# Two-layer graph network on one core: row maxima put back in natural order by one-hot products on TensorE instead of scattered stores

### What does this kernel compute?

```python
h = jnp.maximum(_layernorm(x), 0.0)
x = x + attention(h, adj, W, b, a_s, a_r)   # H = h@W.T+b; softmax over neighbours of
                                            # leaky_relu(s_i + r_j); att @ H
h = jnp.maximum(_layernorm(x), 0.0)         # x is now x1
h = h @ weight
p = jnp.maximum(adj @ h + bias, 0.0)
out[i] = max over j with adj[i, j] != 0 of p[j]      # finfo.min where adj[i, j] == 0
x = x + out
```

### What was edited?

The maxima of a ranked tile are no longer scattered. For each tile, ScalarE builds one-hot matrices (ranked row against natural row, a bank of 512 natural rows at a time, as relu(1 - 2*(column - row)^2)), and TensorE multiplies them with the tile's results and adds the products up in PSUM: a tile of a group of n tiles takes n products of 128x128x128 in float32. When the last tile of a group has been added, VectorE finishes each bank (`final`): it takes the maximum with the row's own p (first two groups), which is loaded in natural order in place of one gather per tile, and adds x1, loaded in natural order too; ScalarE's queue stores the bank with a plain DMA. x1 now travels with y: the scatter to `y_table` writes rows of 2*D, the gathers from it use doubled indices, and the separate stores of x1 to `x1_ranked` are gone. The buffers of results take the place of the records, of which there are now 12, each held until its scatter to `y_table` has landed.

```diff
-C_SLOTS = [k + (q < DENSE_FROM) for q, k in enumerate(A_SLOTS)]
+C_SLOTS = list(A_SLOTS)
...
+HOT = 12
+BANKS = [(g, a + u, min(BATCH, n - u)) for g, (a, n, _) in enumerate(GROUPS) for u in range(0, n, BATCH)]
...
-        x1_ranked = nc.dram_tensor("x1_ranked", [NR, P, D], F32).ap()
-        y_table = nc.dram_tensor("y_table", [N + 1, D], F32).ap()
+        y_table = nc.dram_tensor("y_table", [N + 1, 2 * D], F32).ap()
...
-                    sp.wait_ge(s_rec, 16 * sum(m for _, m, _ in GROUPS[:g - 1]))
+                    sp.wait_ge(s_rec, 16 * sum(m for _, m, _ in GROUPS[:g]))
...
-            for m in range(RECORDS):
-                sp.wait_ge(s_tin[m], 32 * len(range(m, NR, RECORDS)))
-            sp.dma_start(x1_all, x1_ranked.rearrange("q p d -> p q d")).then_inc(s_x1in, 16)
...
-                        column = LIST + j if j < A_SLOTS[q] else OWN1
-                        slot = srec_u[g][:, i, column:column + 1]
+                        slot = srec_u[g][:, i, LIST + j:LIST + j + 1]
-            def store_out(n):
-                g, i, _ = RANKED[ranked_tile(n)]
-                pool.wait_ge(s_max, n + 1)
-                pool.indirect_dma_start(out, bass.IndirectOffsetOnAxis(srec_u[g][:, i, ROW:ROW + 1], 0),
-                                        results[:, n % RESULTS, :], None).then_inc(
-                                            s_result[n % RESULTS], 16)
             for n in range(NC):
                 if n == HUB_AT:
                     pool.wait_ge(s_segin, 16)
                 gather_p(n)
-                if n >= 3 and segment_tile(n - 3) is None:
-                    store_out(n - 3)
...
                 if q >= RECORDS:
-                    act.wait_ge(s_tin[q % RECORDS], 32 * (q // RECORDS))
+                    act.wait_ge(s_result[(q - RECORDS) % RESULTS], 16 * ((q - RECORDS) // RESULTS + 1))
...
-                act.dma_start(x1_ranked[q, :, :], trec[:, q % RECORDS, 0:D]).then_inc(s_tin[q % RECORDS], 16)
...
+            def load_bank(b):
+                g, t, u = BANKS[b]
+                if b >= 2:
+                    act.wait_ge(s_final, b - 1)
+                act.dma_start(x1_in[b % 2][:, 0:u, :], y_table[t * P + 1:(t + u) * P + 1, D:2 * D].rearrange(
+                    "(u p) d -> p u d", p=P)).then_inc(s_yin[b % 2], 16)
+                if g < 2:
+                    act.dma_start(own_in[b % 2][:, 0:u, :], p_table[t * P + 1:(t + u) * P + 1, :].rearrange(
+                        "(u p) d -> p u d", p=P)).then_inc(s_yin[b % 2], 16)
+            def store_bank(b):
+                _, t, u = BANKS[b]
+                act.wait_ge(s_final, b + 1)
+                act.dma_start(out[t * P:(t + u) * P, :].rearrange("(u p) d -> p u d", p=P),
+                              turned_out[b % 2][:, 0:u, :]).then_inc(s_bankout[b % 2], 16)
+            def square_hot(c):
+                q, b = HOTS[c]
...
+                if c >= HOT:
+                    act.wait_ge(s_turnedout, c - HOT + 1)
+                act.activation(hot[:, c % HOT, 0:width], hub_iota[:, 0:width], ACT.Square,
+                               bias=hot_row[:, hot_column(g, i, b):hot_column(g, i, b) + 1]).then_inc(s_square, 1)
+            def finish_hot(c):
...
+                act.wait_ge(s_square, NR + c + 1)
+                act.activation(hot[:, c % HOT, 0:width], hot[:, c % HOT, 0:width], ACT.Relu, scale=-2.0,
+                               bias=ones_row[:, 0:1]).then_inc(s_hot, 1)
+            act.wait_ge(s_ptable, 1)
+            load_bank(0)
+            load_bank(1)
+            act.wait_ge(s_constants, 2)
+            square_hot(0)
+            for n in range(NC):
+                if segment_tile(n) is None:
+                    for b in range(GROUP_BANKS[RANKED[ranked_tile(n)][0]]):
+                        c = turned(n, b)
+                        if c + 1 < len(HOTS):
+                            square_hot(c + 1)
+                        finish_hot(c)
+                for b in stores_behind(n):
+                    store_bank(b)
+                    if b + 2 < len(BANKS):
+                        load_bank(b + 2)
...
+            def turn_back(n):
...
+                pe.wait_ge(s_max, n + 1)
+                for j, b in enumerate(banks):
+                    c = turned(n, j)
+                    pe.wait_ge(s_hot, c + 1)
+                    for u in range(BANKS[b][2]):
+                        last = pe.matmul(psO[b % len(psO)][:, u * D:(u + 1) * D], hot[:, c % HOT, u * P:(u + 1) * P],
+                                         results[:, n % RESULTS, :], start=False, stop=True, skip_group_check=True)
+                    last.then_inc(s_turnedout, 1)
...
             def best_of(n):
...
-                        dve.wait_ge(s_result[n % RESULTS], stored_by(n - RESULTS))
+                        g = RANKED[ranked_tile(n - RESULTS)][0]
+                        dve.wait_ge(s_turnedout, turned(n - RESULTS, GROUP_BANKS[g]))
...
-                    dve.tensor_tensor(result, row, x1_all[:, q, :], ALU.add)
...
+            def final(b):
+                g, t, u = BANKS[b]
+                to, psum = turned_out[b % 2], psO[b % len(psO)]
+                dve.wait_ge(s_turnedout, turned(GROUP_LAST[g], b - BANK_FIRST[g]) + 1)
+                dve.wait_ge(s_yin[b % 2], bank_loads(b))
+                if b >= 2:
+                    dve.wait_ge(s_bankout[b % 2], 16 * (b // 2))
...
+                for j in range(u):
+                    best = to[:, j, :] if g < 2 else psum[:, j * D:(j + 1) * D]
+                    dve.scalar_tensor_tensor(to[:, j, :], best, none_col[:, t + j:t + j + 1], x1_in[b % 2][:, j, :],
+                                             ALU.add, ALU.add)
+                dve.drain().then_inc(s_final, 1)
```

More of the change, by code:

```diff
@@ L38 @@
 NR = len(RANKED)
+FIRST = [sum(n for _, n, _ in GROUPS[:g]) for g in range(NG)]
 STREAM = [t for a, n, _ in GROUPS for t in range(a, a + n)] + [0]
@@ L161, in ranked_tile, with position, turned, hot_column @@
     return n if n < HUB_AT else n - HUB_TILES
-def stored_by(n):
-    y_rows = len(range(n % RESULTS, NR, RESULTS))
-    return 16 * (y_rows + len([i for i in range(n + 1) if i % RESULTS == n % RESULTS and segment_tile(i) is None]))
+def position(q):
+    return q if q < HUB_AT else q + HUB_TILES
+NONE = -2.0 ** 100
+HOT = 12
+BANKS = [(g, a + u, min(BATCH, n - u)) for g, (a, n, _) in enumerate(GROUPS) for u in range(0, n, BATCH)]
+BANK_FIRST = [[g for g, _, _ in BANKS].index(g) for g in range(NG)]
+GROUP_BANKS = [len([1 for h, _, _ in BANKS if h == g]) for g in range(NG)]
+GROUP_LAST = [position(FIRST[g] + n - 1) for g, (_, n, _) in enumerate(GROUPS)]
+def turned(n, bank):
+    return sum(GROUP_BANKS[RANKED[ranked_tile(i)][0]] for i in range(n) if segment_tile(i) is None) + bank
+def hot_column(g, i, bank):
+    return sum(GROUP_BANKS[h] * GROUPS[h][1] for h in range(g)) + i * GROUP_BANKS[g] + bank
+def finals_behind(n):
+    return [b for b, (g, _, _) in enumerate(BANKS) if min(GROUP_LAST[g] + 1 + b - BANK_FIRST[g], NC - 1) == n]
+def stores_behind(n):
+    return [b for b, (g, _, _) in enumerate(BANKS) if min(GROUP_LAST[g] + 3 + b - BANK_FIRST[g], NC - 1) == n]
+def bank_loads(b):
+    return 16 * BATCHES // 2 + 16 * sum(2 if BANKS[c][0] < 2 else 1 for c in range(b % 2, b + 1, 2))
 def sums_behind(step):
@@ L361, in build @@
         s_rows = [sem(f"s_rows{i}") for i in range(BUFS)]
-        s_tin = [sem(f"s_tin{i}") for i in range(RECORDS)]
+        s_tin = [sem(f"s_tin{i}") for i in range(RESULTS)]
         s_raw, s_shift, s_square = (sem(n) for n in ("s_raw", "s_shift", "s_square"))
@@ L373, in build @@
         s_split = sem("s_split")
-        s_pscat = [sem(f"s_pscat{i}") for i in range(BUFS)]
+        s_pscat = sem("s_pscat")
         s_rT, s_rTsb, s_rrow = sem("s_rT"), sem("s_rTsb"), sem("s_rrow")
@@ L389, in build @@
                                                                        "s_segin"))
-        s_lowst, s_x1in = sem("s_lowst"), sem("s_x1in")
-        s_best = [sem(f"s_best{i}") for i in range(HUB_TILES)]
+        s_lowst, s_doubled = sem("s_lowst"), sem("s_doubled")
+        s_hot, s_turnedout, s_final = (sem(n) for n in ("s_hot", "s_turnedout", "s_final"))
+        s_bankout = [sem(f"s_bankout{i}") for i in range(2)]
+        s_best = sem("s_best")
         s_max, s_prefill, s_hubmax, s_hubout, s_hubdone = (
@@ L532, in _ @@
             sp.wait_ge(s_hubdone, 16)
-            for n in range(NC - RESULTS, NC):
-                sp.wait_ge(s_result[n % RESULTS], stored_by(n))
+            for i in range(2):
+                sp.wait_ge(s_bankout[i], 16 * len(range(i, len(BANKS), 2)))
             with sp.If(general(sp) > 0):
@@ L665, in _ @@
             pool.wait_ge(s_ptable, 1)
-            for m in range(BUFS):
-                pool.wait_ge(s_pscat[m], 16 * (len(Y_SLOTS) // BUFS))
+            pool.wait_ge(s_doubled, 2)
+            pool.wait_ge(s_pscat, 16 * len(Y_SLOTS))
             def gather_p(n):
@@ L817, in tile_rows @@
                 for q in AT_STEP[n - 2]:
```

(75 more changed lines are left out.)

82 lines of the change are left out of this document (50 added, 32 removed).

### Where does the old version spend its time?

One profiled execution on the slowest core, in us unless ns is written; L12 is line 12 of the kernel. 1 busy time (PEld: TensorE's weight loads), 2 busy tenths in 40 slices (PEclk: granted clock), 3 DMA queues, 4 the chain that ended last, 5 costly groups with the idle time before them and its releaser, 6 DMA issues.

```text
span 2748.3 us, 18970 instructions
## 1 busy us (share of the span) xinstructions
PE 970.1 (35%) x4522; PEld 543.8 (20%) x4522; DVE 1425.4 (52%) x3294; ACT 451.8 (16%) x1516; POOL 1554.6 (57%) x1587
## 2 busy tenths in 40 slices
PE   3764155525145536523657996800000000000000
PEld 1441034313123313322623442300000000000000
DVE  6888667856344634535265552526545554341131
ACT  1631135402123303532410000000000000000000
POOL 0002745462665454667454554667777777747776
PEclk8987577867576767755868997955555555555555
DMA  9999757888575879832441221151232212111221
GB/s 355 405 382 400 207 180 282 323 199 346 178 292 191 311 266 388 316 86 56 120 121 52 74 77 36 46 132 53 59 66 56 55 47 47 44 35 53 55 57 39
DMA packets 155027, 445.50 MB, mean 162 GB/s; under 512 B 34066, under 2 KB 80965, under 8 KB 122014
## 3 DMA queue, kind: packets, MB, share of 16 engines
q1 hardware_dynamic: 80478, 311.93, 30.0%
q0 software_dynamic: 52256, 112.54, 17.0%
q10 hardware_dynamic: 22176, 19.77, 2.3%
HBM read 406.16 MB, written 37.94 MB: 162 GB/s over the span
## 4 chain that ended last, share of the span: by engine, by line
POOL 20%; issue 18%; DVE 16%; another core or an unknown queue 15%; PE 13%; DVEq 9%; DMA 3%; SPq 3%; ACT 2%; ACTq 0%; POOLq 0%
POOL rec_all L683 10%; PE psV L1115 9%; POOL ring L683 8%; DVE words L1243 2%; DMA a_buf<-in_adj 2%; DVEq L1242 2%; PE psV L942 2%; POOL out L689 2%; DVE words L1234 2%; DVE words L1238 2%; DVEq L1237 2%; SPq L412 2%; PE psH L998 1%; DVE rec_all L1267 1%
## 5 line engine op out<-in xcount | busy, mean ns | idle before, releaser
L611 POOL DMA_INDIRECT ring<-h_table,srec x512 | 498.7, 974 | 296.2 <-issue 188.8
L683 POOL DMA_INDIRECT rec_all<-p_table,srec x350 | 354.8, 1014 | 113.0 <-issue 108.5
L942 PE MATMUL psV<-a_buf,bit_ident 128*128 128x512 bf16 x1024 | 314.9, 472 | 233.7 <-DMA a_buf<-in_adj 157.4
L1125 PE MATMUL psH<-ones_row,flag_col 128*1 128x1 f32 x2 | 0.2, 163 | 745.8 <-issue 745.8
L683 POOL DMA_INDIRECT ring<-p_table,srec x189 | 190.8, 1009 | 59.4 <-issue 59.4
L646 POOL DMA_INDIRECT ring<-y_table,srec x193 | 187.5, 972 | 62.5 <-issue 61.9
L998 PE MATMUL psH<-ring,ident 128*128 128x128 f32 x1024 | 165.7, 326 | 142.5 <-issue 51.0
L1115 PE MATMUL psV<-rec_all,a_buf 128*128 128x512 bf16 x888 | 201.2, 382 | 18.7 <-issue 17.9
L942 PEld LDWEIGHTS psV<-a_buf,bit_ident 128*128 128x128 bf16 x1024 | 114.9, 115 | 416.6 <-issue 278.0
L1353 DVE TENSOR_REDUCE squares<-rec_all 128x128 f32<-128x768 f32 (+14 forms) x51 | 81.2, 1592 | 223.4 <-DMA rec_all<-p_table,srec 169.3
L998 PEld LDWEIGHTS psH<-ring,ident 128*128 128x128 f32 x1024 | 158.0, 239 | 153.2 <-issue 140.4
(11 more groups left out here) (232 smaller groups left out, 2133.9 us busy)
## 6 DMA issues: line engine op xcount, KB each, us to landing
a_buf<-in_adj SPq DMA_DIRECT2D x256, 1024.0 KB
ring<-h_table,srec POOLq DMA_INDIRECT x512
trec<-records ACTq DMA_DIRECT2D x63, 128.5 KB
packed<-wbuf ACTq DMA_DIRECT2D x28, 256.0 KB
a_buf<-packed SPq DMA_DIRECT2D x7, 1024.0 KB
rec_all<-p_table,srec POOLq DMA_INDIRECT x350
h_table<-stage POOLq DMA_DIRECT2D x16, 258.0 KB, 7.7
a_buf<-r_row SPq DMA_DIRECT2D x1, 4096.0 KB
```

The costliest lines, as they stand in the source:

```text
L611: pool.indirect_dma_start(ring[:, A_AT[q] + j, :], None, h_table, bass.IndirectOffsetOnAxis(srec_u[g][:, i, LIST + j:LIST + j + 1], 0)).th ...
L683: pool.indirect_dma_start(ring[:, at + j, 0:D] if at < RING else side[:, at - RING + j, :], None, p_table, bass.IndirectOffsetOnAxis(slot, ...
L942: last = pe.matmul(psV[n % 2][:, h * BANK:(h + 1) * BANK].rearrange("p (g n) -> p g n", n=P), bit_ident[:, k, :], rows[:, :, k, :], start= ...
```

### How long did it take before?

| | |
|---|---|
| median of 3 runs | 2755.49 us (2755.38 to 2760.54) |
| profiled execution | 2759.53 us, span 2748.3 us |
| PE busy | 970.1 us (35%) |
| DVE busy | 1425.4 us (52%) |
| ACT busy | 451.8 us (16%) |
| POOL busy | 1554.6 us (57%) |
| mean granted TensorE clock | 0.667 |

### Faster or slower?

Run time went up by 0.73%.

| | before | after |
|---|---|---|
| median of 10 runs | 2758.01 us (2751.77 to 2765.83) | 2778.36 us (2770.45 to 2786.63) |
| profiled execution's span | 2748.3 us | 2771.8 us |
| last pass begins | 1804.6 us | 1805.4 us |
| end of GpSimd's last instruction | 2733.3 us | 2716.0 us |
| from there to the end | 15.0 us | 55.8 us |

The change makes the kernel slower: the ratio is 1.0073, 95% interval 1.0054 to 1.0091. The stages ahead of the last pass take the same time in both, so all of the loss lies in the last pass.

The account below looks back on a forecast made before the run. The prediction took GpSimd, issuing indirect gathers one after another, to bound the last stage: 2755 - 150 (work removed) + 15 (TensorE lag) + 27 (end) = 2647 us; it predicted 2648 us, with 8 in 10 between 2615 and 2685.

Parts of the forecast that it names:

- GpSimd bounds the pass, and the change frees it of 150 us: Last stage: 63 output scatters (113.6 us with waits) and 27 own-row gathers (36 us) leave GpSimd's path, together 150 us.
- A product costs 0.24 or 0.46 us, so TensorE keeps up with GpSimd and ends about 15 us behind: Last tiles: TensorE's float32 products, at fast or slow clock, end level with GpSimd or some 35 us behind; 15 us taken.
- ScalarE's two passes run ahead: Last stage: ScalarE's passes over 512 columns, estimated 0.65 us each, near 5 us a tile, stay ahead.
- The end costs 15 + 27 = 42 us more: After the last maximum: 15 us TensorE lag, then products, four bank sums, a load and a store, 27 us more.
- The other side: New waits of DVE on TensorE and ScalarE on scattered records stall GpSimd over 110 us, about 2770 us; slower: 0.08.
- The early stages keep their time: Stages before the last: only slightly different record traffic, for which nothing was counted.

### Why was the prediction wrong?

The forecast was 2648 us, faster; the kernel measured 2778.36 us against 2758.01, slower by 0.7%.

**Main cause.** In the last pass GpSimd issues a gather every 1.25 us, and while it does so without a break, TensorE gets only about 0.73 instructions per us started, however short they are. The change puts 4132 instructions (2066 products' records and as many loads) on TensorE in just that pass. Result and one-hot buffers are therefore freed late, VectorE waits for TensorE, and GpSimd waits for VectorE: 163 us that had not been there, against 181 us of GpSimd's work that the change took away. So GpSimd's last instruction ends only 17 us earlier, and the part behind it is 41 us longer. Four facts show the cause:

- In 90 us beside 73 back-to-back gathers TensorE put through 66 instructions and was busy 14% of the time; in 60 us at the end of the kernel, with nine gathers in all, it put through 878.
- A stream of 150 products that wait for nothing and that nothing waits for, put into the kernel before at the start of this pass, took 322 us; with a 0.22 us fill by GpSimd after each gather, which sets the gathers 1.44 us apart, it took 36 us.
- The changed kernel with that fill, which only adds work to the engine that bounds the pass, took 2703.57 us, 0.9799 of the kernel before and about 2.7% less than the change alone by the two ratios (1.0073 to 0.9799). GpSimd no longer waited for VectorE at all.
- The changed kernel with the one-hot banks multiplied in 522 instructions instead of 4132 (operands exchanged and cut to bfloat16, so that the output is not the kernel's) took 0.9698 of the kernel before. Here the columns through the array are fewer too; with the operands exchanged alone, so the same columns in a quarter of the instructions, it was 0.9882.

Point by point:

- *GpSimd bounds the pass, and the change frees it of 150 us.* Right: 114 us for the scatters and 35 for the 27 gathers. Another 32 us came off because a gather took 1.26 us in place of 1.31, 181 us in all; but that came with GpSimd's pauses, for in the run with 522 instructions, where most of the pauses were gone, a gather took 1.31 us again.
- *A product costs 0.24 or 0.46 us, so TensorE keeps up with GpSimd and ends about 15 us behind.* This is the step that failed. The price of a product is right (0.37 us each in the first tile, 0.27 us later, where the products follow one another without gaps), but it is not what limits TensorE there. I read it around 750 us of the kernel before, where GpSimd had 6 instructions in 20 us. The same trace had the warning, at the end of the pass ahead: 29 TensorE instructions beside 24 gathers and scatters in 30 us (0.97 per us), against 941 beside 60 in a stretch of 100 us just ahead. Windows of the kernel before (start:end, length, busy time and instructions of PE, PEld, DVE, ACT, POOL, granted clock, DMA share, GB/s):

```profile
740.00:760.00 20.00, 10.31 (x59) 9.10 (x60) 3.88 (x14) 0.60 (x3) 4.85 (x6) 0.66 0.26 85
1540.00:1640.00 100.00, 100.00 (x471) 46.17 (x470) 59.63 (x201) 3.17 (x5) 57.37 (x60) 1.00 0.23 68
1650.00:1680.00 30.00, 7.75 (x15) 1.45 (x14) 1.82 (x8) 0.00 (x0) 22.62 (x24) 0.52 0.23 52
```

  GpSimd's 60 instructions in 100 us stand 1.67 us apart on average, the 24 in 30 us 1.25 us. In the 100 us they come in short runs 1.25 us apart with pauses of some 3 us between, and TensorE is busy all the time: pauses are enough, with no fill by GpSimd. In the third stretch TensorE's timeline has single products behind gaps of 2.2 and 2.9 us that end in nothing but "issue":

```profile
1669.46 0.58 PE L1115 MATMUL psV<-wbuf,a_buf 128*128 128x512 bf16 x1 [2.92 <-issue]
1672.26 0.58 PE L1115 MATMUL psV<-wbuf,a_buf 128*128 128x512 bf16 x1 [2.22 <-issue]
```

- *ScalarE's two passes run ahead.* Right up to the last tiles: 0.71 us each for the 0.65 estimated. Cutting them to one column, 0.29 us each, left the kernel at 1.0059 of the one before.
- *The end costs 15 + 27 = 42 us more.* The number came out, by luck: the time behind GpSimd's last instruction went from 15.0 to 55.8 us, 41 us more. The forecast meant 15 us of lag on TensorE and then one tile of products, four sums, a load and a store. What fills it is work that TensorE's stalls had pushed behind: from 2702 to 2762 us ScalarE is busy nearly all the time (96 passes, 58.3 of 60 us, as many as the one-hots of twelve tiles take), so it paces the last tiles. With spaced gathers the part behind GpSimd's last instruction was 28.5 us, 13.5 more than before.
- *The other side: VectorE waiting for a free result buffer chains the engines until GpSimd stalls for over 110 us, about 2770 us.* I named it and gave it 0.08. It is what happened, with 163 us of stalls; ScalarE's waits in the first stage, which I named with it, cost nothing. The waits followed from the size of TensorE's rate, which I had not measured beside the gathers.
- *The early stages keep their time.* Right: the pass begins at 1805.4 us, before at 1804.6.

What stays open is which part of the chip the gathers and the instruction issue share. The rows give its size, as an estimate. In the changed kernel the slow issue outlasts a run of gathers by about 0.15 us for each gather of the run: 17.9 us behind 119 of them, 8.8 behind 58, 3.9 behind 24. And in the kernel before the gathers themselves slow down after some 170 to 200 without a long pause, from one every 1.25 us to one every 1.40 us (191 of GpSimd's instructions in the 240 us from 1810 us on, 200 in the 280 us from 2090 us on):

```profile
1850.14 0.94 POOL L683 DMA_INDIRECT rec_all<-p_table,srec  x1 [0.30 <-issue]
...
2690.19 1.10 POOL L683 DMA_INDIRECT rec_all<-p_table,srec  x1 [0.30 <-issue]
```

Both fit one thing that is taken for 1.40 us by each gather: gathers that come every 1.25 us leave a backlog of 0.15 us each, and gathers every 1.44 us leave none. That is argued from these rows; no run tried a spacing between, and none tells what the thing is. Whether the loading of instructions has a part in it, or the profiler's recording, was not tried.

### What carries over to other kernels?

An idle engine's price for new work has to be read from a stretch in which the other engines do what they will do beside it; here that meant counting TensorE instructions per us beside a row of back-to-back gathers, 0.73 in place of 5 to 15. Where products must run beside gathers, make them few and wide, or leave a small gap between gathers: 0.2 us more per gather made the changed kernel about 75 us faster (2778 to 2704 us), though GpSimd was the engine that bounds the pass. An engine whose idle time is all "issue", in gaps that differ by equal steps, was here not short of work, and the length of its instructions was not its limit (14% busy).

### What did the runs show of the hardware?

- TensorE's issue beside gathers every 1.25 us falls to about 0.7 instructions per us, in gaps of 1.03, 1.73, 2.43 and 3.13 us, so steps of 0.70 us; at a gather every 1.44 us it is at least 5.1 per us (461 in 90 us, with work not always at hand). Loads and products, float32 and bfloat16 alike are slow. ScalarE showed gaps of 1.46 us at the same rhythm. Where between the two intervals the change lies was not tried; the estimate above puts it near 1.40 us.
- It doesn't set in at once: in the stream of products that waited for nothing, 88 ran in 22 us first. It outlasts the gathers, by 3.9 to 17.9 us on TensorE in the changed kernel, the longer the run of gathers was, and by 25 us on ScalarE in the run with 522 instructions.
- Bandwidth doesn't explain it: in the slow stretch the DMA engines were 20% busy and moved 53 GB/s, and in the 100 us of the kernel before in which TensorE ran at full rate they were 23% busy and moved 68 GB/s. The queues in the slow stretch:

```profile
q0 software_dynamic: 3544, 7.28, 17.3%
q8 instruction: 2, 0.03, 0.1%
```

  (the changed kernel, 1840 to 2000 us: packets, MB, share of 16 engines; the first queue holds GpSimd's gathers).
- The Trainium skill, "SBUF — State Buffer", section "Who interferes with whom", says that "DMA never contends with a compute engine". Taken as a promise on time, this did not hold for gathers that GpSimd issues: TensorE put 461 instructions through in 90 us beside spaced gathers and 66 beside unspaced ones, at a DMA share of 0.18 and 0.20, and the measurement decides here. That section speaks of the ports of SBUF; whether the contention is there, no run here shows.
